# A fused attention and quantised feed-forward kernel: k moved over ScalarE's queue, products and fills reordered, squares of the first tile's h on VectorE

**Profile.** How to read it: one execution, slowest core, us unless ns; L and a number is a source line. 1 busy time by engine, 2 the same in 40 slices (tenths; PEclk the granted TensorE clock), 3 DMA queues, 4 the chain that set the end, 5 groups by cost and what they waited for, 6 DMA issues and landing times.

```text
span 138.7 us, 2094 instructions; the slowest of 8 cores (134.9 to 138.7 us)
## 1 busy us (share of the span) xinstructions
PE 123.8 (89%) x753; PEld 47.6 (34%) x753; DVE 95.1 (69%) x149; ACT 86.4 (62%) x143; POOL 55.6 (40%) x93
## 2 busy tenths in 40 slices
PE   6998992999999999989999999999959997399890
PEld 2342340536233343333333343344422223254440
DVE  5026988347667795976868869994778792789902
ACT  0060559606888695964773757868599939992330
POOL 7123000000999994509999597000013206512000
PEclk9999997579999999999999999999995559959999
DMA  6799999999999100100000000000000000000021
GB/s 118 183 316 305 317 319 277 386 338 309 120 210 364 45 2 9 32 6 5 0 0 0 5 0 0 0 5 0 0 0 0 0 0 0 0 0 5 0 78 76
DMA packets 5324, 13.28 MB, mean 96 GB/s; under 512 B 881, under 2 KB 1537, under 8 KB 4546
## 3 DMA queue, kind: packets, MB, share of 16 engines
q1 hardware_dynamic: 5168, 13.14, 32.4%
q10 hardware_dynamic: 146, 0.00, 0.1%
HBM read 12.20 MB, written 0.52 MB: 92 GB/s over the span
## 4 chain that ended last, share of the span: by engine, by line
PE 61%; DVE 17%; issue 7%; ACT 6%; DMA 5%; SPq 1%; POOL 0%; DVEq 0%; ACTq 0%
PE mx L357 17%; DVE max_cols L695 7%; PE pv L433 6%; PE ks L539 5%; DMA k_rows<-masks 5%; PE ks L369 4%; PE pv L532 3%; PE ks L328 3%; PE mx L499 3%; PE ks L499 3%; PE ks L532 3%; ACT wqk_in L1108 2%; ACT k_rows L1103 2%; PE mx L389 2%; PE ks L308 1%
## 5 line engine op out<-in xcount | busy, mean ns | idle before, releaser
L695 DVE TENSOR_REDUCE max_cols<-mx 128x2 f32<-128x1024 f32 x32 | 38.7, 1222 | 15.0 <-PE mx L357 15.0
L357 PE MATMUL mx<-k_rows,q_rows 32*128 32x512 f32 x128 | 34.0, 654 | 4.6 <-DMA k_rows<-masks 2.9
L1189 POOL TENSOR_SCALAR raw<-raw,wstat 128x512 f32<-128x512 f32 x32 | 22.2, 706 | 28.5 <-DVE wstat L726 28.5
L1027 ACT ACTIVATE probs<-ks 128x512 f32<-128x512 f32 x44 | 23.9, 596 | 10.1 <-PE ks L369 10.1
L369 PE MATMUL ks<-q_rows,k_rows 32*128 32x512 f32 x88 | 27.9, 637 | 0.2 <-ACT probs L1027 0.2
L433 PE MATMUL pv<-probs,vone 128*32 128x256 f32 x256 | 19.2, 389 | 0.0
L1197 POOL TENSOR_SCALAR raw<-raw 128x512 f32<-128x512 f32 x28 | 17.5, 640 | 0.0
L357 PEld LDWEIGHTS mx<-k_rows,q_rows 32*128 32x128 f32 x128 | 9.3, 186 | 17.6 <-issue 11.9
L1007 ACT ACTIVATE spare<-raw 128x1024 bf16<-128x1024 f32 x14 | 14.7, 1049 | 0.0
L433 PEld LDWEIGHTS pv<-probs,vone 128*32 128x32 f32 x256 | 5.7, 108 | 18.9 <-issue 13.1
L989 ACT ACTIVATE q_rows<-ks,row_consts 128x512 f32<-128x512 f32 x4 | 3.1, 777 | 12.0 <-DVE masks L686 10.6
(11 more groups left out here) (173 smaller groups left out, 193.1 us busy)
## 6 DMA issues: line engine op xcount, KB each, us to landing
raw<-w SPq DMA_DIRECT2D x8, 1024.0 KB, 12.5
g_all<-ln_g SPq DMA_DIRECT2D x1, 1024.0 KB, 9.9
b_all<-ln_b SPq DMA_DIRECT2D x1, 1024.0 KB, 12.0
wqk_in<-wqk SPq DMA_DIRECT2D x5, 128.0 KB, 5.5
xs<-x SPq DMA_DIRECT2D x2, 256.0 KB, 5.1
out<-raw SPq DMA_DIRECT2D x2, 256.0 KB, 2.1
k_rows<-masks SPq DMA_DIRECT2D x12, 32.0 KB, 4.2
wv_in<-wv SPq DMA_DIRECT2D x1, 256.0 KB, 5.7
```

Of the source, the lines that this page charges most:

```text
L357: mm = pe.matmul(mx[:, bank + b], q_rows[lane(j), g, P * i:P * (i + 1)], k_rows[lane(j), g], start=True, stop=True)
L695: dve.tensor_reduce(cols, mx[:, bank:bank + 2], AX, ALU.max, negate=True).then_inc(mx_read, 1)
L1027: act.activation(probs[:, r % ROUNDS, j], ks[:, bank], ACT.Exp).then_inc(ks_read, 1)
L1189: scaled = pool.tensor_scalar(piece(i, n, p), piece(i, n, p), wstat[:, i, 2:3], ROUND, ALU.mult, ALU.add)
```

**Old kernel.**

- time before, median of 3 runs: 140.41 us (139.83 to 140.62)
- the profiled execution, span of its slowest core: 138.7 us (cores from 134.9 to 138.7)
- TensorE matmul busy: 123.8 us, 89%
- VectorE busy: 95.1 us, 69%
- ScalarE busy: 86.4 us, 62%
- GpSimd busy: 55.6 us, 40%
- mean granted clock of TensorE, slowest core: 0.926
- chain that ended last: PE 61%, DVE 17%, issue 7%, ACT 6%, DMA 5%

**Reference program.**

```python
# x (8, 256, 512), mask (8, 512); per core one x (256, 512): C = 256, T = 512
# attention over T, 16 heads of 16 channels
Q, K, V = (proj(Wq), proj(Wk), proj(Wv))
att = einsum('bhqd,bhkd->bhqk', Q, K) / 4 + b
att = softmax(att * m + (1 - m) * -1e30)
y = (att @ V).reshape(B, T, C).transpose(0, 2, 1)       # 256 rows of 512

def bitlinear158(x, w, b):                              # w is ternary after weight_quant
    return act_quant(rms_norm(x)) @ weight_quant(w).T + b
# act_quant: scale = 127 / max|row|, round, divide; weight_quant: scale = 1 / mean|w|, round, clip to -1..1

h = gelu(silu(bitlinear158(y, w1, b1)))                 # 256 rows of 2048
h = layer_norm(h, ln_g, ln_b)
out = x + bitlinear158(h, w2, b2)
```

**Modification.**

- k of group 1 is moved by ScalarE's DMA queue, ahead of `set_q(1)`, and no longer by SyncE's. The loads of the last two blocks of wqk stand in the middle of the loads of w1, b1 is loaded over ScalarE's queue, and b1 is split before the first maximum instead of between the sixth and the seventh.
- The first products of tile 0 are moved one place up against `values`, `turn_sums` and `make_y`; silu takes the first two blocks in one instruction; the squares of y of tile 1 move from ScalarE to VectorE. The fill ahead of `turn_y(1)` grows from 6 to 10, and one of 2 is added ahead of `first_product(1, 0)`.
- `squares(0, 0)` moves from ScalarE to VectorE, and `scale_h(0)` moves in between the two halves of `centre` of tile 1. The two scalings of the layer norm's variance move from GpSimd to VectorE.
- `turn_h(0, c)` and `second_product(0, c)` are interleaved two by two, two fills are placed on `gelu_done`; ahead of `turn_h(1, 0)` the fills on the squares of tile 1 (4 and 5) become one of 3 on its largest value.
- ScalarE makes the first step of the rounding of the last two quarters of tile 1's h, and VectorE evicts its last transposed quarter.

The diff (context shortened, the declarations of semaphores left out):

```diff
@@ -274,12 +275,11 @@
...
                 sp.dma_start(wv_in[:], wv).then_inc(wv_loaded, 16)
-                sp.dma_start(b1_in[:], b1.rearrange("(n r) -> n r", r=P)).then_inc(b1_loaded, 16)
                 for c in range(WCH):
                     load_weight(0, c)
-                load_qk(3)
-                load_qk(4)
-                place_k(1)
+                    if c == WCH // 2 - 1:
+                        load_qk(3)
+                        load_qk(4)
                 for c in range(WCH):
@@ -527,7 +527,10 @@
...
                         pe.wait_ge(w2_ready, 2 * (c + 1))
-                    pe.wait_ge(h_back[t], c + 1)
+                    if t and c == TQ - 1:
+                        pe.wait_ge(last_back, 1)
+                    else:
+                        pe.wait_ge(h_back[t], c + 1)
                     for q in range(FT // TQ * c, FT // TQ * (c + 1)):
@@ -600,33 +603,39 @@
...
                 first_product(0, 0)
+                first_product(0, 1)
                 for part in range(2):
                     values(GROUPS * TT - 1, part)
-                first_product(0, 1)
+                first_product(0, 2)
                 turn_sums(GROUPS - 1)
-                first_product(0, 2)
+                first_product(0, 3)
                 make_y(1)
-                first_product(0, 3)
                 pe.wait_ge(pair_read, 2 * len(LATE))
-                idle(pairs[0][:, 0], 6)
+                idle(pairs[0][:, 0], 10)
                 turn_y(1)
                 turn_inv(1)
+                idle(pairs[0][:, 0], 2)
                 for c in range(FC):
...
                 idle(pairs[2][:, 0], 6)
-                for c in range(TQ):
-                    turn_h(0, c)
-                for c in range(TQ):
-                    second_product(0, c)
+                for c in range(2):
+                    pe.wait_ge(gelu_done, 3 + c)
+                    idle(ks[:, 0], 5)
+                turn_h(0, 0)
+                turn_h(0, 1)
+                second_product(0, 0)
+                second_product(0, 1)
+                turn_h(0, 2)
+                turn_h(0, 3)
                 pe.wait_ge(ln_done, 4)
                 idle(ks[:, 0], 5)
-                pe.wait_ge(h_sq, 3)
-                idle(ks[:, 0], 4)
-                pe.wait_ge(h_sq, 4)
-                idle(ks[:, 0], 5)
+                second_product(0, 2)
+                second_product(0, 3)
+                pe.wait_ge(h_max, 2)
+                idle(ks[:, 0], 3)
                 turn_h(1, 0)
@@ -782,6 +791,12 @@
...
+                def y_squares():
+                    dve.wait_ge(y_ready, 1)
+                    dve.scalar_tensor_tensor(out=o_sums[:, 1], in0=y[:], scalar=1.0, in1=y[:], op0=ALU.mult, op1=ALU.mult,
+                                             accum_out=ystat[:, 1, 0:1]).then_inc(y_sq, 1)
@@ -845,11 +860,10 @@
...
                 set_k()
+                split_b1()
                 for m in range(TILES):
...
                         take_k(1)
-                    if m == 6:
-                        split_b1()
                     maximum(m)
@@ -909,6 +923,15 @@
...
+                def variance(t, c):
+                    s = hstat[:, t]
+                    dve.wait_ge(ln_sq, 2 * t + c + 1)
+                    if c:
+                        dve.wait_ge(ln_var, 2 * t + 1)
+                    dve.tensor_scalar(s[:, 10:11], s[:, 12 + c:13 + c], 1.0 / F, s[:, 10:11] if c else EPS, ALU.mult, ALU.add
+                                      ).then_inc(ln_var, 1)
@@ -924,14 +947,26 @@
...
                     dve.wait_ge(h_max, t + 1)
-                    scales(hstat[:, t], h_rms, t + 1, handed=t == 0)
-                def quantise_h(t, c):
+                    scales(hstat[:, t], h_rms, t + 1, handed=True)
+                def quantise_h(c):
                     cols = slice(F // TQ * c, F // TQ * (c + 1))
-                    dve.tensor_scalar(h_round[t][:, cols], h[t][:, cols], hstat[:, t, 6:7], ROUND, ALU.mult, ALU.add).then_inc(h_rounded, 1)
-                    dve.wait_ge(h_rounded, c + 1)
-                    dve.tensor_scalar(h_whole[:, cols], h_round[t][:, cols], -ROUND, None, ALU.add).then_inc(h_q[t], 1)
+                    if c < TQ // 2:
+                        dve.wait_ge(h_scale_ready, 2)
+                        dve.tensor_scalar(h_round[1][:, cols], h[1][:, cols], hstat[:, 1, 6:7], ROUND, ALU.mult, ALU.add
+                                          ).then_inc(h_rounded, 1)
+                        dve.wait_ge(h_rounded, c + 1)
+                    else:
+                        dve.wait_ge(h_q_act, c + 1)
+                    dve.tensor_scalar(h_whole[:, cols], h_round[1][:, cols], -ROUND, None, ALU.add).then_inc(h_q[1], 1)
+                def last_turn_evac():
+                    c = TQ - 1
+                    dve.wait_ge(h_turned[1], c + 1)
+                    dve.tensor_copy(h_t[1][:, FT // TQ * c:FT // TQ * (c + 1)],
+                                    turned_whole(c).rearrange("p (q r) -> p q r", r=P)).then_inc(last_back, 1)
@@ -948,8 +983,9 @@
...
                 y_copy(1)
+                y_squares()
+                y_variance(1)
                 largest(1)
-                y_variance(1)
                 quantise_y(1)
@@ -958,21 +994,27 @@
...
                 centre(0, 0)
+                variance(0, 0)
                 centre(0, 1)
+                variance(0, 1)
                 shift(0)
                 largest_h(0)
+                squares(0, 0)
                 squares(0, 1)
-                scale_h(0)
                 mean_h(1)
                 centre(1, 0)
+                variance(1, 0)
+                scale_h(0)
                 centre(1, 1)
+                variance(1, 1)
                 shift(1)
...
                 for c in range(TQ):
-                    quantise_h(1, c)
+                    quantise_h(c)
                 for t in range(UB):
                     worth(hstat[:, t], wstat[:, 1, 1:2])
+                last_turn_evac()
                 finish(0)
@@ -988,6 +1030,14 @@
...
+                def place_first_k():
+                    act.wait_ge(k_taken, 1)
+                    act.wait_ge(k_const, GROUPS - 1)
+                    for j in range(GH):
+                        act.dma_start(k_rows[LANE * j:LANE * j + DH, 1], k_moved[LANE * j + DH:LANE * (j + 1)]
+                                      ).then_inc(k_in_place[1], 16)
@@ -1040,21 +1090,19 @@
...
-                def y_squares(o):
-                    if o == 0:
-                        act.wait_ge(mx_read, max_use("y", 0)[0] + 1)
-                    else:
-                        act.wait_ge(y_ready, 1)
-                    ge(act, y_sq, o)
-                    act.activation(o_sums[:, o], y[:], ACT.Square, accum_out=ystat[:, o, 0:1]).then_inc(y_sq, 1)
+                def y_squares():
+                    act.wait_ge(mx_read, max_use("y", 0)[0] + 1)
+                    act.activation(o_sums[:, 0], y[:], ACT.Square, accum_out=ystat[:, 0, 0:1]).then_inc(y_sq, 1)
...
                 act.dma_start(bias1[:], bias.partition_broadcast(P)).then_inc(bias_loaded, 16)
+                act.dma_start(b1_in[:], b1.rearrange("(n r) -> n r", r=P)).then_inc(b1_loaded, 16)
                 set_q(0)
...
                 act.activation(mask_all[:], pv[:], ACT.Copy).then_inc(mask_copied, 1)
+                place_first_k()
                 set_q(1)
@@ -1077,7 +1125,7 @@
...
                     if b == Y_MAX_SLOT:
-                        y_squares(0)
+                        y_squares()
                 for r in LATE:
@@ -1131,10 +1179,8 @@
...
                 act.activation(spare_column[:], minus_half[:], ACT.Silu)
-                silu(0, 0)
-                silu(0, 1)
+                silu(0, 0, 1)
                 silu(0, 2)
-                y_squares(1)
                 silu(0, 3)
@@ -1142,20 +1188,24 @@
...
                 silu(1, 0, 1)
-                squares(0, 0)
                 silu(1, 2, 3)
...
                 deviations(1, 1)
+                h_turn_evac(0, 0)
+                h_turn_evac(0, 1)
                 act.wait_ge(h_scale_ready, 1)
...
                     quantise_h(0, c)
-                for c in range(TQ):
-                    h_turn_evac(0, c)
                 squares(1, 0)
                 squares(1, 1)
-                for c in range(TQ):
+                h_turn_evac(0, 2)
+                h_turn_evac(0, 3)
+                act.wait_ge(h_scale_ready, 2)
+                for c in range(TQ // 2, TQ):
+                    quantise_h(1, c)
+                for c in range(TQ - 1):
                     h_turn_evac(1, c)
@@ -1220,25 +1270,21 @@
...
-                var_steps = [0]
-                def inverse_rms(s, sums, var, root, summed, done, ready):
-                    pool.wait_ge(summed, done - (summed is ln_sq or done > 2))
-                    pool.tensor_scalar(s[:, var:var + 1], s[:, sums:sums + 1], 1.0 / F, EPS, ALU.mult, ALU.add).then_inc(var_step, 1)
-                    pool.wait_ge(summed, done)
```

(23 more changed lines are left out.)

**Outcome.** Slower: a run takes 0.67% more time than it did.

| | kernel before | changed kernel |
|---|---|---|
| median | 140.06 us (15 runs) | 141.00 us (15 runs) |
| ratio to before, 95% interval | | 1.0067 (1.0041 to 1.0092) |
| spans of the cores in the profiled execution | 134.9 to 138.7 us | 136.8 to 139.1 us |

The change made the kernel slower by 0.7%; 132.8 us had been forecast. The 140.41 us of the front are the median of the first three of the 15 runs of the kernel before. In some executions of every kernel the cores of one die run longer at a lower clock; the ratios leave such executions out.

A forecast was written before the change was run, and what follows sets the result against it. TensorE was taken to carry the end for 61% of its chain of waits, held up in three places; 3.8 + 2 + 2 + 0.5 - 0.65 = 7.6 us gained, so 132.8 us, range 129.5 to 137.0.

The forecast's parts named there:

- the move of k: TensorE's wait for k of group 1: over ScalarE's queue it lands by about 20.6 instead of 24.44, worth 3.5 to 4 us.
- Tile 1's first product: Four blocks at the full clock take 5 us instead of 9; net worth about 2 us if the clock holds.
- The delay of y: Moving make_y behind the last block of tile 0's first product makes y later by about 1.4 us.
- Fewer fills ahead of the last transposes: At the end, a fill of 3 instead of 14 lets the transposes of h start at once, worth 2 us.
- rounding shared with ScalarE: At the end of the kernel, sharing the rounding with ScalarE adds perhaps 0.5 us of gain.
- The scale in the middle of the centring: scale_h(0) placed in the middle of the centring costs about 0.65 us.
- The strongest way to the other side: k no sooner, half clock in tile 1's product, clock falling in the second product: about 142.5 us; slower given 0.04.
- the DMAs that land no sooner: Part of the slower case: ScalarE's issues of the k DMAs delay set_q(1) and land no sooner; no separate size.
- the later y with the half clock still in tile 1's product: Part of the slower case: the half clock stays in tile 1's product, with y 1.4 us later.
- a clock that falls in the second product: Part of the slower case: the thinner fills let the clock fall in the second product; no separate size.

**Why the prediction was wrong.**

Forecast was 132.8 us, 7.6 us faster; the kernel became 0.7% slower, 141.0 us against 140.06. The main cause of the loss, shown by undoing it alone, is the handling of tile 0's h at the end: with both halves' squares on VectorE and the scale made between the halves of tile 1's centring, everything that the scale releases comes late. With that part alone undone the changed kernel ran at 0.9898 (0.9823 to 0.9972) of the time before, instead of 1.0067, so this part costs about 2.4 us; in the profiled executions it is 1.7 us, counted from the start of tile 0's first product to the start of the last step of tile 1 (42.16 against 40.46 in the median of the cores). A second cause is TensorE's new order in tile 0's first product: with that alone undone the ratio was 1.0000 (0.9963 to 1.0036), 0.9 us better than the changed kernel; by the traces it costs 1.2 us once the first part is undone, and most of that is hidden as long as it stands. With both undone it was 0.9845 (0.9801 to 0.9890): what remains of the change is worth about 2.2 us, and the two parts ate more than that. That the gain stayed so far below 7.6 us is, above all, the move of k, which was forecast at 3.8 us and brought nothing.

Point by point:

- **The largest step that failed: k of group 1 was to land at 20.6 us over ScalarE's own queue, worth 3.8 us. It was worth nothing.** On the slowest cores the last DMA of k landed at 24.38 us instead of 24.44, 6.71 us after its issue. The prediction took the wait for the order within one queue, and no row stood behind the 20.6. What k waited for was the traffic of w1 on the DMA engines that both queues share: with w2's loads held back k still took 6.37 us, with w1's second half held back as well it took 2.01. Putting k back in SyncE's queue left the ratio at 1.0052 against 1.0067. The granted clock behind the wait stood at half for 6.8 us, as it had in the kernel before, as the gap stayed. The Trainium skill says the same of queues in "DMA: Bandwidth & Descriptors", section "Issuing engines are not separate DMA queues": DMAs started by different engines run on the same 16 DMA engines and interleave. This case's traces agree, with 6.71 us beside w1 and 2.01 us without its second half.
- **Tile 1's first product was to gain about 2 us net, if the clock held.** The delay of y was sized well: 1.4 us forecast, 1.3 measured (y is copied 7.32 us after the start of tile 0's first product instead of 6.03, and after 6.03 again with the order undone). Three things were not foreseen. The page shows the slowest core, and on it the product took 8.98 us at the half clock; six of the eight cores had run it in 4.99 to 5.21 us all the while, so for them there was no clock to win back; from the copy of y to the last step of tile 1 those six took 34.57 to 34.80 us, and the two with the slow product 35.86 and 36.51. The longer fill did not hold the clock: make_y now stands last, so the fill starts with VectorE's whole chain from y to its rounding still ahead, and TensorE idles 1.48 us ahead of the transposes instead of 1.08. Seven cores of eight then took 6.4 to 6.8 us for the product; in the old order with the same ten fills the idle time is 0.20 us and all eight cores take 5.21. And this slower product did not reach the end of the changed kernel: with the squares and the scale put back and the new order kept, the last step of tile 1 starts 33.14 to 33.17 us after the copy of y, on the two cores that took 5.21 us for the product as on the six that took 6.4 to 6.8. What the order costs is the later y.
- **Fewer fills ahead of the last transposes were to bring 2 us, and rounding shared with ScalarE 0.5. The first was priced from one core.** On the slowest core the transposes started 3.12 us after the scale of tile 1, but on six cores 1.84 to 2.07. With both losing parts undone they start 1.38 us after it on all eight: 0.6 us in the median, and not 2. In the changed kernel itself nothing of it is left. The fill went from 3.19 to 0.81 us, but the second product of tile 0 ran until 130.2 us and kept TensorE from the transposes, which began at 130.69 instead of 130.32. Neither the fills nor the shared rounding were timed alone, and which parts make up the 2.2 us of the rest stays open.
- **The scale in the middle of the centring was to cost 0.65 us, and the squares of tile 0 on VectorE had no price at all. This is the step that turned the result.** The three small steps of the scale do take 0.65 us of VectorE. The step that failed was to stop there. On the slowest core the root of tile 0's squares was ready 17.16 us after the copy of y, against 16.25 with the part undone, as VectorE now makes both halves' squares; and the scale then waited for the first half of the centring and started at 18.19 instead of 16.35. The scale releases GpSimd's rounding of tile 0, which runs 2.31 us and stands in GpSimd's program ahead of the root that tile 1's shift waits for. So the rounding ended at about 122.15 us and the root began only then, although the variance was there from 121.06, and shift waited 1.65 us; with the part undone it waited 0.67. From the mean of tile 1's h to its shift the median grew from 4.74 to 5.23 us; with the part undone it was 4.37. Behind it, from the shift to the scale of tile 1, it grew from 5.28 to 5.65 us, as ScalarE was still evicting and rounding tile 0's h and began tile 1's squares only at 124.62 on the slowest core; it was 5.28 with the part undone.
- **The strongest way to the other side** named the DMAs that land no sooner, the later y with the half clock still in tile 1's product, and a clock that falls in the second product. The first two came true. The third is seen, as the clock was at half for 3.4 us around the start of tile 0's second product on all eight cores, but it was at half there for at least as long in the kernel before, and the thinner fills were not the reason: TensorE idled 2.76 us on the slowest core ahead of tile 0's transposes, which wait for the late rounding. With the squares and the scale put back, and the same fills, that idle time was at most 0.56 us and the clock was never at half between 110 and 130 us. GpSimd's queue was not named, and it stands in the middle of the largest loss.

**What to carry to other kernels.**

When an operation is moved later in one engine's program, follow what it releases on the other engines, and look there for work of the next tile that stands behind it in a fixed order: here three small operations of 0.65 us, with a pass of 1.2 us over the squares moved ahead of them, became about 2 us (2.4 by the times, 1.7 by the traces), through a rounding of 2.31 us ahead of a root of 0.55. Before a stage is priced from the page, read it on all cores: a product that took 8.98 us on the slowest core took 5.2 on six others, and a wait of 3.1 us was 2 us there. A fill is judged by the idle time that is left behind it, not by its length. When two kernels are compared in single traces, count from a landmark just ahead of the edit: of 2.5 us by which y came earlier with the old order, 1.2 were there before the edit had any effect. A small DMA is not freed by another issuing queue while megabytes stand ahead of it on the same DMA engines; ask what traffic is in flight at its issue.

**What the runs showed of the hardware.**

- A DMA of 32 KB, issued on ScalarE's queue while the 4 MB of w1 were being loaded over SyncE's, took 5.8 to 7.2 us from issue to landing, and 1.9 to 2.2 us with half of w1 (and w2) held back. It is a wait and not a slow transfer: on the slowest core of the changed kernel the first of its 2 KB packets started at 20.14 us, 4.4 us after the first of the four DMAs was issued, and no packet took more than 0.14 us. With w2 alone held, the DMA engines' mean busy share fell from 1.01 to 0.69 and then 0.23 before k landed; that the last engine to empty set the landing would fit, but no trace here shows the engines one by one.
- GpSimd's rounding stretched beside a VectorE instruction with two inputs: its two operations took 1.36 us in the kernel before on the slowest core, while VectorE was idle for most of them, and 2.31 us in the changed kernel, beside the centring. VectorE was held up in turn only where the rounding had begun first: with the squares and the scale put back the rounding began at 118.43 us and the half of a centring behind it, at 118.55, took 1.64 us; in the changed kernel the centring began at 119.65, ahead of the rounding at 119.84, and took 1.27. The Trainium skill has this in "SBUF — State Buffer", section "Who interferes with whom": a VectorE instruction with two SBUF inputs contends with a GpSimd one that reads SBUF. The traces agree.
- The same gap of TensorE did not always cost the clock. Ahead of the transposes of y it idled 1.47 to 1.48 us on every core of the five kernels with the new order, and tile 1's product was slowed on 7, 6, 5, 2 and 2 of 8 cores. With 1.08 us, in the kernel before, it was slowed on 2 of 8, and with 0.18 to 0.20 us on none of 16.
